# Attention: another order of the light pairs, and a third context buffer

**Profiler page.** How to read it: one execution, slowest core, us unless ns; L and a number is a source line. 1 busy time by engine, 2 the same in 40 slices (tenths; PEclk the granted TensorE clock), 3 DMA queues, 4 the chain that set the end, 5 groups by cost and what they waited for, 6 DMA issues and landing times. The chain is left out here.

```text
span 888.7 us, 15988 instructions
## 1 busy us (share of the span) xinstructions
PE 811.7 (91%) x5944; PEld 553.1 (62%) x5944; DVE 662.7 (75%) x1576; ACT 423.5 (48%) x624; POOL 238.3 (27%) x284
## 2 busy tenths in 40 slices
PE   3599999999796989897899999999999999999997
PEld 2479898887785969784645545544455545445544
DVE  5766866677866575755579987899998888899823
ACT  4241423333323232322156655676766666666783
POOL 2773745445335242412111110001010111100111
PEclk9799999999999999997999999999999999999999
DMA  9500000003030212171323440423221332332001
GB/s 321 204 1 1 0 2 1 1 1 113 1 114 27 82 63 83 63 202 69 107 67 89 96 94 18 104 58 75 61 54 43 96 84 60 68 77 51 23 2 48
DMA packets 27869, 60.55 MB, mean 68 GB/s; under 512 B 3216, under 2 KB 11920, under 8 KB 26704
## 3 DMA queue, kind: packets, MB, share of 16 engines
q1 hardware_dynamic: 27792, 59.54, 24.0%
HBM read 44.71 MB, written 18.74 MB: 71 GB/s over the span
## 5 line engine op out<-in xcount | busy, mean ns | idle before, releaser
L1309 DVE TENSOR_REDUCE mxp<-bank 128x1 f32<-128x512 f32 x384 | 242.5, 684 | 22.4 <-PE bank L853 21.4
L1044 ACT ACTIVATE pr<-pairA 128x1024 f32<-128x1024 f32 (+1 forms) x160 | 150.3, 940 | 126.8 <-PE pairA L874 103.2
L896 PE MATMUL bank<-pr,vv 128*32 128x256 f32 (+1 forms) x2304 | 165.8, 377 | 0.7 <-ACT cxT L1054 0.5
L1459 POOL TENSOR_SCALAR_AFFINE_SELECT pr<-pr 128x256 f32<-128x256 f32 x128 | 50.8, 409 | 396.3 <-ACT pr L1044 396.3
L1044 ACT ACTIVATE pr<-pairB 128x1024 f32<-128x1024 f32 (+2 forms) x160 | 135.7, 848 | 3.1 <-PE pairB L874 3.1
L1315 DVE CUSTOM_DVE_ANT_0 junk<-bank,cmask 128x128 bf16<-128x128 f32 (+3 forms) x256 | 117.7, 487 | 24.7 <-PE bank L853 22.7
L896 PEld LDWEIGHTS bank<-pr,vv 128*32 128x32 f32 x2304 | 66.2, 109 | 68.8 <-issue 39.1
L853 PE MATMUL bank<-ks,qs_early 63*128 63x512 f32 (+3 forms) x264 | 93.7, 435 | 11.3 <-DVE mxp L1309 3.4
L853 PEld LDWEIGHTS bank<-ks,qs_early 63*128 63x128 f32 x264 | 42.7, 187 | 53.7 <-DVE mxp L1309 26.0
L853 PE MATMUL bank<-ks_late,qs_late 63*128 63x512 f32 (+3 forms) x200 | 72.1, 418 | 2.4 <-DVE mxp L1309 0.7
L853 PE MATMUL bank<-ks_late,qs_early 63*128 63x512 f32 (+3 forms) x176 | 63.3, 414 | 3.0 <-DVE mxp L1309 1.4
(11 more groups left out here) (162 smaller groups left out, 1401.9 us busy)
## 6 DMA issues: line engine op xcount, KB each, us to landing
scr_q<-qks SPq DMA_DIRECT2D x24, 256.0 KB
scr_k<-qks SPq DMA_DIRECT2D x24, 256.0 KB
qs_early<-scr_q SPq DMA_DIRECT2D x44, 126.0 KB
ks_late<-scr_k SPq DMA_DIRECT2D x10, 512.0 KB
ks<-scr_k SPq DMA_DIRECT2D x8, 384.0 KB
ks_late<-scr_k SPq DMA_DIRECT2D x8, 384.0 KB
ks<-scr_k SPq DMA_DIRECT2D x6, 512.0 KB
qs_late<-scr_q SPq DMA_DIRECT2D x20, 126.0 KB
```

What stands on the lines that cost most here:

```text
L896: mm = pe.matmul(bank[0][32 * c:32 * c + 32, lo - hf * 2 * P:2 * P], vv[:, kt, 2 * p + e, :], pr[:, g % 4, e, lo:(hf + 1) * 2 * P], start= ...
L1044: act.activation(pr[:, g % 4, :, off:], gu[g % 2][:, :, off:], ACT.Exp, scale=QK_SCALE)\
L1309: dve.tensor_reduce(to, scores[:], AX_X, ALU.max).then_inc(S["mx_red"], 1)
L1459: pool.affine_select(out=square, in_=square, compare_op=ALU.is_ge, fill=0.0, base=0, pattern=[[0, 2], [1, P]], channel_multiplier=-1).then ...
```

**Timings so far.**

| what | value |
|---|---|
| time, median of 3 runs | 892.35 us (890.94 to 895.93) |
| the profiled execution's own time | 890.46 us |
| its span | 888.7 us |
| mean granted TensorE clock in it | 0.971 |
| TensorE matmul (PE) busy | 811.7 us, 91% |
| VectorE (DVE) busy | 662.7 us, 75% |
| ScalarE (ACT) busy | 423.5 us, 48% |
| GpSimd (POOL) busy | 238.3 us, 27% |
| row maxima, full blocks (line 1309) | 384 of 684 ns |
| row maxima, diagonal (line 1315) | 256 of 487 ns |
| exponentials into pr (line 1044) | 160 of 940 ns and 160 of 848 ns |

**Task.**

```python
xn = _layernorm(x)
q = (xn @ W_q.T)        # 16 heads of 16
c_kv = xn @ W_dkv.T
k, v = c_kv @ W_uk.T, c_kv @ W_uv.T
scores = jnp.einsum('bhqd,bhkd->bhqk', q, k)
scores = jnp.where(causal, -jnp.inf, scores)
attn = jax.nn.softmax(scores / np.sqrt(HEAD_DIM), axis=-1)
ctx = jnp.einsum('bhqk,bhkd->bhqd', attn, v)
x = x + ctx @ W_o_w.T + W_o_b + ffn(xn)
```

**Patch.** The order of the steps is another. Before, the eight pairs of block 1 and the eight of block 2 came alone, then five pairs of block 3 with one light pair each, two pairs of block 3 alone, and a last group of (3, 7) with three light pairs. After, the first four pairs of block 2 have one light pair each, the other four come alone, then seven pairs of block 3 alone, and a last group of (3, 7) with four light pairs. The order in which the blocks are finished (1, 2, 3, 0) stays. The buffer of contexts, cx, has three parts in place of two, and block 0 has one of its own; only block 3 still waits for a part to come free.

```diff
-HEADS_FIRST = [[(1, p)] for p in range(PAIRS)] + [[(2, p)] for p in range(PAIRS)]
-GROUPS = HEADS_FIRST + [[(3, p), (0, p)] for p in range(5)] + [[(3, 5)], [(3, 6)], [(3, 7), (0, 5), (0, 6), (0, 7)]]
+GROUPS = [[(1, p)] for p in range(PAIRS)] + [[(2, p), (0, p)] for p in range(4)] + [[(2, p)] for p in range(4, PAIRS)]
+GROUPS += [[(3, p)] for p in range(PAIRS - 1)] + [[(3, PAIRS - 1)] + [(0, p) for p in range(4, PAIRS)]]
 STEPS = [s for group in GROUPS for s in group]
 TURN = {s: n for n, s in enumerate(STEPS)}
 FINISH = [s[0] for s in STEPS if s[1] == PAIRS - 1]
+CONTEXT = {1: 0, 2: 1, 3: 0, 0: 2}
...
-        cx = sb("cx", [P, 2, TPB, D], F32, s23)
+        cx = sb("cx", [P, 3, TPB, D], F32, s23)
...
-                        mm = pe.transpose(bank_of(step)[:, tiles(k)], cx[:, FINISH.index(j) % 2, i, tiles(k)], ident[:])
+                        mm = pe.transpose(bank_of(step)[:, tiles(k)], cx[:, CONTEXT[j], i, tiles(k)], ident[:])
...
-                    rank = FINISH.index(j)
-                    if rank >= 2:
-                        wait(dve, "fin_turned", ("fa", FINISH[rank - 2], TPB - 1))
+                    if j == 3:
+                        wait(dve, "fin_turned", ("fa", 1, TPB - 1))
...
-                        to = cx[:, FINISH.index(j) % 2].rearrange("p (h t) (g d) -> p t g h d", t=2, d=DH)[:, t, 2 * p:2 * p + 2]
+                        to = cx[:, CONTEXT[j]].rearrange("p (h t) (g d) -> p t g h d", t=2, d=DH)[:, t, 2 * p:2 * p + 2]
```

**After the run.** Faster: a run takes 0.81% less time than it did.

Over 20 executions each, the kernel takes 885.00 us after the change (881.58 to 890.52) and 891.94 us before (886.85 to 898.97). The ratio is 0.9919, with a 95% interval of 0.9900 to 0.9938: faster by 0.8%, 5.5 to 8.9 us. The prediction was 892.6 us, no change.

The account below looks back on a forecast made before the run. The prediction took TensorE to set the pace of the attention. From 892.35 us it took 0.3 us for fewer waits and added 0.6 us for the tail, giving 892.6 us, range 889.5 to 895.8.

Parts of the forecast that it names:

- TensorE sets the pace: Attention stage: TensorE is the limit, busy 19.4 to 19.8 of each 20 us from 780 to 840 us.
- VectorE relief worth at most the 1.3 us of matmul waits: Attention body: taking maxima off VectorE returns at most TensorE's 1.3 us of waits for row maxima, taken as -0.3 us.
- VectorE's 3.9 us of causal maxima go to where it is idle: Eight causal maxima, about 487 ns each, leave the body for beside the last heavy pair, where VectorE is idle more.
- A fourth light pair at the end adds 0.6 us of gaps: Tail: TensorE idles about 0.6 us for each of three light pairs, so a fourth adds some 0.6 us.
- Four light pairs moved from block 3 to block 2 return nothing: Body: the four pairs only move to block 2, where VectorE has a little room; no separate gain was summed.
- The third buffer and the wait it takes away do nothing: Context buffers: the third one removes a wait that was not binding, so no time was counted for it.
- The finish is the same work: Kernel end: the last chain of transposes, copies and the store is unchanged, so no time was counted for it.

Follow-up runs that it names:

- the buffer alone: Order of the kernel before, with only the third context buffer and its one wait added: 893.41 us, ratio 1.0001.
- the last group alone: Kernel before with the third context buffer, four light pairs beside block 3 and the fifth moved into the last group: 886.75 us, ratio 0.9932.

**Why the prediction was wrong.**

**The main cause.** It gives some 3 of the 7 us gained. The attention works through pairs of heads; a light pair is one of the first query block, and (3, 7) is the last heavy one. The change moves the row maxima of one light pair out of a stretch in which TensorE and VectorE are both nearly full, and puts them beside (3, 7), where VectorE was busy 3.17 of 16.34 us. With them in it VectorE is busy 7.09 us there and the step takes 16.49 us, 0.15 us more. The rest of that light pair, its products, lengthened the end by 3.0 us. So it costs 3.2 us where it stands now, and cost 6.1 us beside block 3. With this move alone the kernel took 886.75 us, ratio 0.9932 (0.9907 to 0.9957). With the same order but those maxima put ahead of (3, 7) again, it took 891.74 us, ratio 0.9993, and the step that received them went from 19.18 to 23.50 us: 2.6 us for the maxima, and 1.7 us of waiting for a Q stack that such an early use finds not yet loaded; (3, 7) itself then took 1.1 us longer, partly at a lower clock. The end, 27.96 us, didn't change. So the place of the maxima is shown to be what this gain hangs on; its size, 3 us, is read from the steps.

**The second cause.** A light pair costs 6.3 us beside block 3 and 5.8 to 5.9 us beside block 2, 1.8 us for the four that moved. Moving five of them with nothing else changed gave 888.34 us, ratio 0.9942 (0.9920 to 0.9964), and the waiting of TensorE's weight loads for the row maxima fell from 77.0 to 67.2 us. VectorE's own waiting for score matmuls stayed, 33.8 us against 34.8. Why a light pair fits better beside block 2 was not isolated.

That the first cause is the larger one is read from the steps, 3 us against 1.8; the two whole times don't tell them apart. The gains of the two moves, each measured alone, come to 1.26%, that of the change to 0.81%: the whole times don't simply add up, though the intervals allow that they do.

The account for the attention is 5 x 6.3 - 4 x 5.86 - 3.2 = 4.9 us. It agrees with the 4.8 us between the parts of the two traces, but is no second proof, as its terms are read from these traces and one more. The measured gain is 7 us (5.5 to 8.9). Falls of the granted clock are a part of the difference. The profiled execution before spent 147.65 - 144.85 = 2.8 us more between the contexts of (1, 6) and (2, 7) than the same order undisturbed, with the clock at 0.57 from 528 to 532 us and at 0.64 from 544 to 548 us; that is left out of the 4.8 us. At the end of the kernel such a fall shows in three of the five profiles with three light pairs there (25.95 to 26.32 us, against 24.96 and 24.92 without one), and in none of the three with four light pairs before their last 0.5 us. Over all executions the mean clock was 0.9716 before (40 executions) and 0.9735 after (20), about one fall of 3.4 us to the half level fewer, though with this scatter it could be none. An estimate of its worth is 0.6 us, by how time goes with clock among executions of one kernel, to 1.6 us, the larger price of one fall in the trace before. What is left, some 1 to 2 us, is no more than the interval's own width and stays open, and so does whether the new order as such meets fewer falls.

Point by point:

- *"TensorE sets the pace": too strong, and the step that failed.* It rested on PE busy 19.4 to 19.8 of 20 us and on a list of matmul waits that came to 2.3 us in 200. A PE busy time doesn't tell of pace here: from 756.81 us on three maxima matmuls stood as 1.49 us of busy time, which is 0.50 us each, while the loads of their weights waited 0.44 and 0.41 us for VectorE's reductions. In the whole attention of the kernel before the weight loads waited 77.0 us for the row maxima, the matmuls 3.9 us. With the full reductions cut from 681 to 417 ns and TensorE's work untouched, the kernel fell to 873.42 us, ratio 0.9773, PE rose from 24.43 to 24.94 of 25 us, and the weight loads still waited 60.9 us. So both engines hold each other up in the body, and the sum of such waits shows that VectorE matters, not how much. The Trainium skill warns against judging by such a busy share in "Perfetto Trace Analysis", section "Identifying the Most-Contended Engine": the matmul busy share is "not a good measure of how close you are to roofline". The 2.3% by which the kernel fell bear that out. The Trainium skill, in the same page's section "Summary: the profiler window per engine type", also says that a matmul's end in the profile is an estimate; no run here measures a matmul's true end.
- *VectorE relief worth at most the 1.3 us of matmul waits, taken as 0.3 us: mis-sized.* The bound of 1.3 us came from a list that holds the matmuls' waits alone. Moving one light pair's maxima out of the full stretch is worth some 3 us after its products' cost at the end is paid.
- *VectorE's 3.9 us of causal maxima go to where it is idle: right.* They appear there (3.17 to 7.09 us) and cost 0.15 us.
- *A fourth light pair at the end adds 0.6 us of gaps: counted wrongly.* From the context of (3, 7) to the end TensorE's idle time didn't grow, 24.96 - 18.20 = 6.8 us before and 27.96 - 21.66 = 6.3 us after. What counts is the pair's whole price at each place, 3.2 us at the end against 6.1 us in the body.
- *Four light pairs moved from block 3 to block 2 return nothing: wrong.* No term stood for it in the sum; each cost about 0.45 us less there, four times.
- *The third buffer and the wait it takes away do nothing: right.* With them alone the ratio was 1.0001 (0.9971 to 1.0031).
- *The finish is the same work: right.* A plan that lets more of block 3's finishing steps go beside the light pairs made the stretch after (3, 7) 0.3 us longer, not the 1 to 2.8 us shorter that would have explained the gain. The kernel as a whole took 0.2% less with it (0.9984, 0.9970 to 0.9998), which is not explained.

**What to carry to other kernels.**

When work is moved and none is removed, price the moved piece at both places: how much longer the steps are with it than without it, in the old place and in the new one. The trace before had both prices in part, a pair of block 3 with a light pair at 26 to 27 us and without one at 19 to 21 us. Look at the last heavy step of a software pipeline: the stage that runs ahead has nothing left to do there, and small independent pieces of it can be kept for that place. Before TensorE is called the pace by its busy time, list the waits of its weight loads along with those of its matmuls; then shorten the other engine's work in one run, since here 60.9 of the 77.0 us of such waits stayed when that was done. List the waits of every kind of instruction of an engine too: VectorE's fell from 16.0 to 8.6 us in one kind and rose from 18.8 to 26.1 us in the other.

**What the runs showed of the hardware.**

- Steps repeat closely from one execution to the next where the clock is full: (2, 3) took 15.20 us in the profile before, 15.17 with the buffer alone, 15.16 with the last group alone. So a difference of 0.2 us in one step can be read from single profiles, where the whole time scatters by 12 us (886.85 to 898.97).
- TensorE's granted clock fell from the full level of 2.4 GHz towards the half level of 1.2 GHz within busy stretches too. Before the change PE had been busy 3.78 of 4 us ahead of the fall to 0.57 at 528 us, and the same instructions ran at 1.00 with the buffer alone. Ahead of the fall to 0.64 at 544 us PE was busy 3.12 of 4 us. The two falls fell into the steps (1, 7) and (2, 0), which took 15.3 instead of 14.0 us and 21.6 instead of 20.1 us:

```profile
524.00:528.00 4.00, 3.78 (x29) 1.90 (x21) 3.72 (x11) 2.39 (x4) 0.82 (x2) 1.00 0.02 5
528.00:532.00 4.00, 3.96 (x26) 1.83 (x25) 2.62 (x9) 0.29 (x1) 0.00 (x0) 0.57 0.92 217
...
540.00:544.00 4.00, 3.12 (x29) 1.49 (x29) 2.58 (x9) 2.29 (x4) 0.00 (x0) 1.00 0.00 0
544.00:548.00 4.00, 3.83 (x28) 1.94 (x26) 2.24 (x4) 2.32 (x4) 0.00 (x0) 0.64 0.02 5
```
